# Counting edges on TensorE: re-add slices of one group interleaved with the accumulating matmuls of the next

### Which function is being tuned?

```
x = layernorm(x + gnn(x, src, dst))          # 3 layers, 1,250 nodes, 21,250 edges, 512 features
x = layernorm(x + messages(x, src, dst, ...))

def gnn(x, Ws_self, Ws_neigh, bs, src, dst):
    deg = segment_sum(ones, dst)
    for l in range(3):
        neigh = segment_sum(h[src], dst) / max(deg, 1)
        h = h @ Ws_self[l] + neigh @ Ws_neigh[l] + bs[l]      # relu but for the last
```

### Which lines change?

Each body of the loop now adds back group g and counts group g+1. After each re-add slice of group g comes the first tile's counting matmul of the same slice of group g+1; then come the second tile's three. The first group is counted ahead of the loop, and the last body has re-adds alone. The same nine matmuls a group are issued. The wait for the one-hots of the next group's first tile now stands ahead of the re-adds.

```diff
+            def count_tile(g, h, k, slices):
+                for a, z in slices:
+                    last = mm(psf[:, 1536 * (h % 2) + a:1536 * (h % 2) + z], oh_own[:, h, k, :], oh_dst[:, h, k, a:z],
+                              start=(k == 0), stop=False)
+                return last
+
             def count_group(g, h, counts, same):
-                u = h % 2
-                for k in range(GT):
-                    pe.wait_ge(s["one_hots"], 2 * (g * GT + k + 1))
-                    for a, z in COUNT_SLICES:
-                        last = mm(psf[:, 1536 * u + a:1536 * u + z], oh_own[:, h, k, :], oh_dst[:, h, k, a:z],
-                                  start=(k == 0), stop=False)
-                last.then_inc(s["group_counted"], 1)
+                is_last = isinstance(g, int) and g == G - 1
+                u, n = h % 2, (h + 1) % 4
                 b = one_of_four(nc.tensor, loaded, g, h)
+                if not is_last:
+                    pe.wait_ge(s["one_hots"], 2 * GT * (g + 1) + 2)
                 for i, (a, z) in enumerate(COUNT_SLICES):
                     atleast(pe, s["counts_stored"], NS * (g - 1) + i + 1 if not isinstance(g, int) or g else 0)
                     pe.sem_inc(s["pe_turns"], 1)
                     mm(psf[:, 1536 * u + a:1536 * u + z], same, counts[:, bass.ds(b * NP + a, z - a)],
                        start=False, stop=True).then_inc(s["group_summed"], 1)
+                    if not is_last:
+                        count_tile(g + 1, n, 0, COUNT_SLICES[i:i + 1])
+                if not is_last:
+                    for k in range(1, GT):
+                        pe.wait_ge(s["one_hots"], 2 * GT * (g + 1) + 2 * k + 2)
+                        last = count_tile(g + 1, n, k, COUNT_SLICES)
+                    last.then_inc(s["group_counted"], 1)
+
+            def first_group():
+                for k in range(GT):
+                    pe.wait_ge(s["one_hots"], 2 * k + 2)
+                    last = count_tile(0, 0, k, COUNT_SLICES)
+                last.then_inc(s["group_counted"], 1)
...
+                first_group()
                 over_fours(pe, G, lambda g, h: count_group(g, h, AT_rounded, ident_r[:, :]))
```

### What does the profiler show before the change?

The page is one execution under the profiler, slowest core; times in us unless marked ns, Lnnn a source line. Parts: engine busy times, 40 slices in busy tenths (PEclk is TensorE's granted clock), DMA queues, the critical chain, the costliest instruction groups (busy, mean ns, idle before and its releaser), DMA issues.

```text
span 1249.0 us, 21902 instructions
## 1 busy us (share of the span) xinstructions
PE 1138.3 (91%) x4508; PEld 721.5 (58%) x4535; DVE 897.6 (72%) x2267; ACT 749.9 (60%) x1730; POOL 599.7 (48%) x605
## 2 busy tenths in 40 slices
PE   1788889999999999999959999999999999999865
PEld 0465545555578778778855555555555555555454
DVE  9999987666634322323378999998999999999515
ACT  3455556666632211210068888888988898889634
POOL 2687778784000000000036777777777777777300
PEclk9998999999999999999989999999999999999978
DMA  7221111110010110101075777787877777878612
GB/s 253 64 46 36 12 13 12 11 12 6 0 35 2 43 35 1 43 1 43 7 244 131 185 181 181 187 186 180 186 185 182 183 189 186 185 180 185 139 34 83
DMA packets 49789, 126.92 MB, mean 102 GB/s; under 512 B 10125, under 2 KB 16597, under 8 KB 49485
## 3 DMA queue, kind: packets, MB, share of 16 engines
q0 software_dynamic: 33408, 99.40, 35.2%
q1 hardware_dynamic: 16330, 26.85, 6.4%
HBM read 66.88 MB, written 10.92 MB: 62 GB/s over the span
## 4 chain that ended last, share of the span: by engine, by line
PE 62%; DVE 12%; DMA 9%; issue 7%; POOL 4%; ACT 4%; DVEq 0%; POOLq 0%; ACTq 0%
PE ps L1322 11%; PE ps L1211 9%; DMA agg<-sums_sb 8%; PE ps L1279 8%; PE ps L1410 6%; PE ps L1411 6%; DVE spread L933 6%; PE ps L1397 5%; PE ps L1286 5%; PE ps L1395 2%; PE ps L1230 2%; POOL hid L527 2%; POOL rows L482 1%; PE ps L1202 1%; PE ps L1452 1%
## 5 line engine op out<-in xcount | busy, mean ns | idle before, releaser
L482 POOL DMA_INDIRECT rows<-node_rows,gather_idx x184 | 195.1, 1060 | 74.9 <-POOL gather_idx L477 36.7
L1397 PE MATMUL ps<-WF,hid 128*128 128x512 f32 x552 | 193.8, 459 | 1.6 <-POOL hid L527 1.6
L1411 PE MATMUL ps<-msg,hot 128*128 128x512 f32 x368 | 187.9, 592 | 0.0
L1410 PE MATMUL ps<-msg,hot 128*128 128x512 f32 x368 | 187.7, 591 | 0.0
L751 ACT ACTIVATE msg<-msg,rec 128x128 f32<-128x128 f32 x552 | 178.8, 387 | 3.5 <-DVE msg L1122 3.3
L653 ACT ACTIVATE AT_r<-ps 128x512 f32 (+1 forms) x276 | 125.3, 527 | 69.5 <-PE ps L1286 69.5
L531 POOL MEMSET agg<- 128x5120 f32 x1 | 4.4, 4364 | 327.7 <-PE ps L1211 327.7
L1322 PE MATMUL ps<-GN,AT_r 128*128 128x512 f32 x600 | 143.2, 393 | 3.5 <-DVE GN L916 3.5
L495 POOL DMA_DIRECT2D agg<-sums_sb x92 | 91.5, 995 | 88.4 <-DMA agg<-sums_sb 77.5
L1397 PEld LDWEIGHTS ps<-WF,hid 128*128 128x128 f32 x552 | 106.7, 193 | 42.8 <-issue 30.2
L468 POOL DMA_INDIRECT edge_slots<-erec_b,row_i x96 | 116.7, 1215 | 29.2 <-issue 29.2
(11 more groups left out here) (216 smaller groups left out, 2068.0 us busy)
## 6 DMA issues: line engine op xcount, KB each, us to landing
agg<-sums_sb POOLq DMA_DIRECT2D x92, 512.0 KB, 4.8
x_in<-in_x SPq DMA_DIRECT2D x18, 256.0 KB, 4.8
raw<-in_L_gnn_Ws_neigh SPq DMA_DIRECT2D x3, 1024.0 KB, 7.1
edge_slots<-pads SPq DMA_DIRECT2D x8, 368.0 KB, 10.1
rec<-edge_slots SPq DMA_DIRECT2D x1, 2944.0 KB, 9.8
rows<-node_rows,gather_idx POOLq DMA_INDIRECT x184, 3.6
node_rows<-TAB SPq DMA_DIRECT2D x10, 256.0 KB, 2.8
out<-X SPq DMA_DIRECT2D x9, 256.0 KB
```

The lines of the kernel that those rows point to most:

```text
L482: pool.indirect_dma_start(out=rows[:, h, k, :], out_offset=None, in_=table[:, :], in_offset=bass.IndirectOffsetOnAxis(ap=gather_idx[:, h, ...
L1397: last = mm(ps[:, 2 + k % 2, :], hid[:, h, h_part, k * P:(k + 1) * P], WF[:, w_part, :, :], start=False, stop=(j == 2))
L1410: mm(ps[:, bank, :], own, msg[:, k, M_SA:M_SA + 4, :], start=first, stop=last_k)
L1411: mm(ps[:, bank + 1, :], own, msg[:, k, M_SA + 4:M_ALL, :], start=first, stop=last_k).then_inc(s["edges_summed"], 1)
```

### How long did it take before?

| what | value |
|---|---|
| time, median of 3 runs | 1252.35 us (1250.65 to 1252.7) |
| the profiled execution: its time, its span | 1250.7 us, 1249.0 us |
| TensorE busy, and mean granted clock | 1138.3 us (91%), 0.972 |
| VectorE, ScalarE, GpSimd busy | 897.6, 749.9, 599.7 us |
| the counting stage | about 159 to 352 us of the span |
| shares of the chain of waits: counting matmuls, re-adds | 8%, 5% |

### Did it help?

Change in run time: -0.45%.

| what | before | after |
|---|---|---|
| time, median of 7 runs each | 1252.35 us | 1246.7 us (1244.27 to 1247.84) |
| ratio, 95% interval | | 0.9955 (0.9941 to 0.9969) |
| profiled execution: span, granted clock | 1249.0 us, 0.972 | 1246.2 us, 0.973 |
| counting stage, first count's weight load to first degree sum's | 194.3 us | 190.0 us |

The kernel is faster by 5.65 us, 0.45%, where 23 us were forecast; 4.3 us of it stand in the counting stage of the two profiles. The rest of the span, behind the stage, lay between 893.9 and 898.5 us in the profiled executions of this study, so the remainder is not put down to anything.

The account below looks back on a forecast made before the run. TensorE was taken to pace the counting stage, with pauses and weight loads before re-adds. Saving 0.26 us a group over 92 groups is 24 us, less 1 us for the stage's edges: 1229 us predicted, range 1211 to 1246.

Parts of the forecast that it names:

- VectorE is not the limit: Counting stage: VectorE idles 55.4 us of 193 behind TensorE, so it needs about 1.5 us a group.
- the price of a pair: TensorE, re-add plus count: pause 0.18 + load 0.19 + load 0.10 = 0.47 us, against 0.61 in two places before.
- the base of 2.11 us a group: Counting stage on TensorE before the change: four groups take 8.43 us, 2.11 each, about 0.45 of it no streaming.
- The saving of 0.26 us: Per counting group: two re-add and count pairs save 0.28 us, less 0.02; over 92 groups 24 us.
- nothing for the wait on ScalarE's store: Counting stage: ScalarE's three stores were said only to keep room inside 1.85 us; no wait was priced.
- 0.02 us for what comes back: Taken off each group's 0.28 us because the narrow third slice and the group's first re-add keep their pauses.
- The way to the other side: TensorE: sequencer cannot pass waits, or six float32/bf16 switches cost 0.05 us each; with hiding lost 1270 us; slower: chance 0.08.
- the pure stream: TensorE's limit should the pauses vanish wholly: streaming at 1.65 us a group, giving 1210 us.

### Why was the prediction right in direction and wrong in size?

The forecast was 1229 us (1211 to 1246), from 1252.35; the kernel took 1246.7 us, just past the slow end and with a quarter of the gain.

**Main cause of the measured outcome.** Two things set the pace of the counting stage, and the change shortens neither by much. At the turn of the loop, once in four groups, TensorE's sequencer works through a branch, a load from SBUF, semaphores and addresses in order: 1.90 us from the last re-add to the next (1.93 before the change), longer than the matmuls beside it. In the other three groups the sequencer stands at the wait for ScalarE's store of the same slice of the group before, goes on 0.04 us behind the end of the store in 60 groups of 60, and then needs 0.29 to 0.44 us of its own for the next re-add. Placing a counting matmul behind each re-add brought 0.12 us on average in these three. With the counting one group ahead but not interleaved the kernel took 1251.01 us, ratio 1.0001, so the interleaving is the whole gain. With the load taken out of both kernels (their counts are then not the reference's), the turn group fell from 2.72 to 1.94 us in the changed one and from 2.55 to 2.27 in the kernel before, and interleaving then gained 9.4 us instead of 5.65.

**Right: VectorE is not the limit.** VectorE had made the one-hots up to group 47 when TensorE stalled over group 45, and TensorE got down to 1.71 us a group, at the same VectorE work, when the load and the address instructions were gone.

**Right, on the safe side: the price of a pair.** A re-add with its count was to cost 0.47 us; the re-adds' loads stand 0.37 to 0.44 us apart inside a group. What the pairs were to replace was 0.39 and 0.22 us in two places; the 0.39 held for most re-adds, but in the second and fourth group of a pass the first two stood only 0.26 and 0.24 us apart.

**Wrong: the base of 2.11 us a group.** The prediction spread 8.43 us evenly over four groups and took 0.45 us of pauses for each. In truth three groups took 1.95 us and the one at the loop's turn 2.55. The saving of 0.26 us was multiplied by 92; at 23 of these groups there was nothing to save, and the change even lost 0.17 us at each, since the counts between its re-adds spread them (0.62 us from the first to the third before, 0.82 after) while the way to the next group stayed as long: 23 x 0.26 = 6 us of gain not had, and 23 x 0.17 = 4 us lost. (23 is rounded up: there are 22 such places, 21 of them with the loop's branch.)

**Wrong: nothing for the wait on ScalarE's store.** The prediction asked only whether ScalarE's three stores fit into 1.85 us as work. They do, with 1.48 us busy a group. But each group's re-add waits for the store of the group before, and re-add, store and the sequencer's instructions in a row take 1.75 to 1.90 us. One of the three groups already stood on this row at 1.92 us and went to 1.90.

**Wrong: 0.02 us for what comes back.** In these three groups 0.12 us was saved and not 0.26. Behind the last count the loader now pauses 0.17 to 0.32 us, where it paused 0.12 to 0.19 before, since the counts end sooner and the store and the address work do not. With the address instructions gone too, this pause is 0.12 us, so it is theirs in part. The third re-add's load also stands 0.34 us ahead of the next count's, where it was 0.22 before; that stays so without the address instructions, and its cause is open. Over 69 groups the missing 0.14 us is 10 us. The three terms, 6, 4 and 10 us, are the gap between 24 and 4.3 us in the stage.

**The way to the other side** had a sequencer that can't run ahead past the waits, and costs of changing between float32 and bf16 weights. The first is what happened inside a pass: the sequencer stood 0.3 to 0.4 us at the wait for the store, which took from the gain and did not turn its sign. At the turn it stood at no wait; the store had ended 1.04 us before. On the second: with the load and the address instructions gone, the interleaved groups took 1.71 us where the pure stream was put at 1.65, and groups that were not interleaved 1.68 to 1.78 away from the turn, so it is small here.

No run shortened the store or ScalarE's own instructions ahead of it, so what the stage would take with a faster ScalarE is not shown.

### What carries over to other kernels?

Before an average interval is multiplied by the number of iterations, list the intervals of one pass of the loop one by one: the turn of a rolled loop is an iteration of its own kind, and what hides work elsewhere may not reach it. Where one engine's step waits for another's result of the step before, add up the whole way around, with the sequencers' instructions on both sides; that an engine has room by its busy time says nothing of this sum. On TensorE count the sequencer's instructions between two weight loads, not the pauses alone; here a load and address instructions taken out were worth more (12 us and more) than the order of the matmuls (5.65 us). A wait row that names an engine is to be tested by counting both engines' instructions up to that moment, or by looking how long before it the awaited instruction had ended.

### What did the runs show of the hardware?

- Instructions of TensorE's sequencer are dear: putting a shift and a mask in place of one load of a register from SBUF (0.30 us, up to 0.45) and its two followers, once in four groups, made the changed kernel about 1% faster (ratio 0.9856 against 0.9955), and taking the re-adds' address instructions out as well about another 1% (0.9736).
- A store on ScalarE releases TensorE's sequencer 0.04 us behind its end, but from the re-add's weight load to the start of the store are 0.76 to 0.83 us.
- The branch at the loop's turn was recorded with 0.218 us (median of 21) in both kernels. The Trainium skill has about 0.108 us for a compare-and-branch (Advanced Engine Details and Errata, Control Flow Timing); the measurement decides, and here it is twice that.
- A branch seems to be hidden if matmuls are queued behind which it can run: with the addresses fixed, the turn took 1.71 us in the interleaved kernel, where four counts stand ahead of the branch, and 2.12 us in the other, where nothing follows the last re-add.
- Where TensorE's own sequencer is late, the list of waits named VectorE (14.4 us, 20 times) in one order of the matmuls and ScalarE (9.0 us, 20 times) in another, for the same stall.
